# Second norm of a routed MoE layer: root in one step, smaller last groups, no second function table

## The chip, the cores and the metric

One core of one Trainium2 chip runs the kernel. The metric is device time in microseconds (us), the median of several runs. The profile is one profiled execution of the same program. Its engines are PE (TensorE, matmuls; PEld is its weight loads), DVE (VectorE), ACT (ScalarE), POOL (GpSimd) and SP (SyncE, which only issues transfers here).

## The reference, cut to what matters

Four sequences of 1024 tokens of 256 features, float32, go through an attention-like scan and a layer norm, then through a mixture of 8 experts (each token to one), and a second layer norm without scale or shift:

```python
x = _layernorm(x + attention(x), axis=-1)
# ffn: sel = argmax(x @ gate_w.T); rw = sigmoid(max)
# xs = x * rw ; g = xs @ w_gate[e].T ; u = xs @ w_up[e].T
# ffn(x) = (u * silu(g)) @ w_down[e].T
x = _layernorm(x + ffn(x), axis=-1)      # (x - m) / sqrt(v + 1e-5)
```

The change concerns the second norm, in particular `1 / sqrt(v + eps)`, one value for each token.

## The kernel before, in words

The first part (up to about 85 us of the profile) does the scan, the first norm and the routing, and scatters the normalised rows to DRAM, sorted by expert. The second part reads them back in 39 tiles of 128 rows (`ST` = 39: 32 full tiles of tokens and up to 7 padded ones) and is written as a software pipeline: each engine runs its own `ffn_step(t)` in an order written out by hand, and only semaphores tie the engines together. Tile n passes through:

- SP: load of `fr` (24 buffers). The first 13 tiles are listed early, the others after the last rows have been scattered.
- PE, step n-1: two transposes of `fr` into PSUM bank 0 (L1176). One bank serves all tiles, so the transposes of a tile wait until ACT has copied the tile before it out (`fxt_copied`).
- PE, step n: the gate and up product (L1201), waiting for `fxt`. Step n+2: transpose of `hid` (L1183). Step n+3: the down product y (L1192).
- ACT, step n-1: the copy `fxt` (L384), first in the step. Then in the same step the copy `hidt` of an older tile (L390), the `Silu` (L395) of the current one, and last the final normalisation `fout` (L410) of still older tiles, given by `tiles_out`.
- DVE, step n: `hid` (L1020), after the `Silu`. Step n+3: residual `x2p` (L1014), statistics `fst` (L1026) and `fmv` (L1030).
- POOL: one indirect scatter of `fout` to the output for each tile (L512), 39 in all, in order.

The root is taken for a group of tiles together. After the last tile of a group, DVE forms variance plus eps, `fve` (L1033). For the groups up to `late` it then computes the inverse root by itself from an integer guess in eight small instructions, the parts 0 to 7 of `newton`. Each part waits for the one before it. They are spread over two steps: there are four places in a DVE step (before `x2p`, after it, after `hid`, at the end), and one part stands at each. One step later `fnm` (minus mean times root, L1007) is formed, and from that step on ACT's `fout` may run, one tile in a step. For the last three groups ACT computes the root with `Ln` and `Exp` (L403, L405), for which another function table is loaded at t = 39 (L398).

With `done_with(g)` = dw the number of tiles up to the end of group g, the order before is: `fve` at the end of DVE step dw+2, parts 0 to 3 in step dw+3, parts 4 to 7 in step dw+4, `fnm` at the start of step dw+5, and the first `fout` of the group at the end of ACT step dw+5. The groups have 4 tiles eight times, then 3, 2, 1 and 1.

Of the kernel before, what the change touches and what calls it, by code (L numbers as in the profile page):

```python
# [22 lines left out]
def wait(engine, sem, value):  # L23

    if not isinstance(value, int) or value > 0:
        engine.wait_ge(sem, value)


def ssm_attention_then_top1_moe(nc: bass.Bass, x, xt, wdbc, wo, gate_pack, bias_rows, bo, a_tiled, wgu, wdn, out):
    fp32, fp32r, i32 = mybir.dt.float32, mybir.dt.float32r, mybir.dt.int32  # L30
    ALU = mybir.AluOpType
    ACT = mybir.ActivationFunctionType
    X_AXIS = mybir.AxisListType.X

    P = 128
# [14 lines left out]
    ST = TILES + E - 1  # L50
# [5 lines left out]
    GROUP, RG = 4, 6  # L56
# [2 lines left out]
    NA = CUT * NB - (E - 1)  # L59
    SB = ST - NA  # L60

    RES_LAG, NMR_LAG = 3, 6

    ctx = ExitStack()
    with ctx:
        def sb(name, shape, dt=fp32):
            return ctx.enter_context(nc.sbuf_tensor(name, shape, dt))

        def sem(name):
            return ctx.enter_context(nc.semaphore(name))  # L70
# [46 lines left out]
        place, dest_f, dest = sb("place", [P, R1, NB, E]), sb("dest_f", [P, R1, NB]), sb("dest", [P, R1, NB], i32)  # L117
# [14 lines left out]
        x2p = sb("x2p", [P, RP, D])  # L132
        fst, fmv = sb("fst", [P, 2, 6]), sb("fmv", [P, RG, GROUP, 2])
        fve, frs, fnm = sb("fve", [P, RG, GROUP]), sb("frs", [P, RG, GROUP]), sb("fnm", [P, RG, GROUP])
        fln = sb("fln", [P, 3, GROUP])
        fout = sb("fout", [P, RO, D])
        root, square, poly = sb("root", [P, GROUP]), sb("square", [P, GROUP]), sb("poly", [P, GROUP])
        ROOT_GUESS, PARTS, CUBIC = 0x5F3759DF, 8, 0.375 ** 0.5
# [33 lines left out]
        hidt_ready, hidt_copied, y_ready, x2p_ready, fst_ready, fmv_ready = sem("hidt_ready"), sem("hidt_copied"), sem("y_ready"), sem("x2p_ready"), sem("fst_ready"), sem("fmv_ready")  # L172
        fve_ready, fnm_ready, fout_ready = sem("fve_ready"), sem("fnm_ready"), sem("fout_ready")
        ln_ready, rstd_pow_ready, rest_step, list_step = sem("ln_ready"), sem("rstd_pow_ready"), sem("rest_step"), sem("list_step")
        fln_ready, late_frs_ready, newton_ready = sem("fln_ready"), sem("late_frs_ready"), sem("newton_ready")
        out_stored = [sem(f"out_stored{i}") for i in range(RO)]

        sizes = [GROUP] * 8 + [3, 2, 1, 1]
        firsts = [sum(sizes[:g]) for g in range(len(sizes))]

        def group(n):

            g = max(g for g in range(len(sizes)) if firsts[g] <= n)
            return g, g % RG, n - firsts[g], n == firsts[g] + sizes[g] - 1

        def out_step(n):

            return n + sizes[group(n)[0]] + NMR_LAG - 1

        last_step = out_step(ST - 1) + 1  # L190
        tiles_out = {t: [n for n in range(ST) if out_step(n) == t] for t in range(last_step)}
        late = len(sizes) - 3

        def done_with(g):

            return firsts[g] + sizes[g]

        def scattered(engine, chunks):

# [6 lines left out]
        def gu_slot(n):  # L206
            return ps[:, 1 + n % 2, 0:2 * F]

        def stored_before(engine, n):

            if n >= RO:
                engine.wait_ge(out_stored[n % RO], 16 * (n // RO))
# [69 lines left out]
        def _(act):  # L282
# [93 lines left out]
                step(Step(0, n, R1))  # L376

            def ffn_step(t):
                nxt, cur, prev, std = t + 1, t, t - 2, t - RES_LAG - 1
                if 0 <= nxt < ST:  # L380
                    act.wait_ge(fxt_ready, nxt + 1)
                    if nxt >= RT:
                        act.wait_ge(gu_ready, nxt - RT + 1)
                    act.activation(fxt[:, nxt % RT, :, :], ps[:, 0, 0:D].rearrange("p (k t) -> p k t", k=KC), ACT.Copy)\  # L384
                       .then_inc(fxt_copied, 1)
                if 0 <= prev < ST:
                    act.wait_ge(hidt_ready, prev + 1)
                    if prev >= 2:
                        act.wait_ge(y_ready, prev - 1)
                    act.activation(hidt[:, prev % 2, :], ps[:, 3, 0:P], ACT.Copy).then_inc(hidt_copied, 1)  # L390
                if 0 <= cur < ST:
                    act.wait_ge(gu_ready, cur + 1)
                    if cur >= 2:
                        act.wait_ge(hid_ready, cur - 1)
                    act.activation(silu_g[:, cur % 2, :], gu_slot(cur)[:, 0:F], ACT.Silu, scale=fr[:, cur % RF, D:D + 1])\  # L395
                       .then_inc(silu_ready, 1)
                if t == ST:
                    act.preload_act_table_set("natural_log_exp_and_others")  # L398
                if 0 <= std < ST and group(std)[3] and group(std)[0] >= late:
                    g, half, i, _ = group(std)  # L400
                    act.wait_ge(fve_ready, g + 1)
                    act.wait_ge(fout_ready, done_with(g - RG))
                    act.activation(fln[:, g - late, 0:i + 1], fve[:, half, 0:i + 1], ACT.Ln).then_inc(fln_ready, 1)  # L403
                    act.wait_ge(fln_ready, g - late + 1)
                    act.activation(frs[:, half, 0:i + 1], fln[:, g - late, 0:i + 1], ACT.Exp, scale=-0.5).then_inc(late_frs_ready, 1)  # L405
                for old in tiles_out.get(t, ()):
                    g, half, i, _ = group(old)
                    act.wait_ge(fnm_ready, g + 1)
                    stored_before(act, old)
                    act.activation(fout[:, old % RO, :], x2p[:, old % RP, :], ACT.Identity, bias=fnm[:, half, i:i + 1],  # L410
                                   scale=frs[:, half, i:i + 1]).then_inc(fout_ready, 1)
# [108 lines left out]
        def _(dve):  # L520
# [444 lines left out]
            def newton(g, part):  # L965


                half, m = g % RG, sizes[g]
                v, z, a, p, done = fve[:, half, 0:m], root[:, 0:m], square[:, 0:m], poly[:, 0:m], g * PARTS + part
                if part == 0:  # L970
                    dve.wait_ge(fve_ready, g + 1)
                    dve.tensor_scalar(z.bitcast(i32), v.bitcast(i32), -0.5, float(ROOT_GUESS), ALU.mult, ALU.add).then_inc(newton_ready, 1)
                else:
                    dve.wait_ge(newton_ready, done)
                if part in (1, 5):
                    dve.tensor_tensor(a, z, z, ALU.mult).then_inc(newton_ready, 1)
                elif part == 2:
                    dve.scalar_tensor_tensor(a, a, CUBIC, v, ALU.mult, ALU.mult).then_inc(newton_ready, 1)
                elif part == 3:
                    dve.scalar_tensor_tensor(p, a, -1.25 / CUBIC, a, ALU.add, ALU.mult).then_inc(newton_ready, 1)  # L980
                elif part == 4:
                    dve.scalar_tensor_tensor(z, p, 1.875, z, ALU.add, ALU.mult).then_inc(newton_ready, 1)
                elif part == 6:
                    dve.scalar_tensor_tensor(a, a, -0.5, v, ALU.mult, ALU.mult).then_inc(newton_ready, 1)
                elif part == 7:
                    if g >= RG:
                        dve.wait_ge(fout_ready, done_with(g - RG))
                    dve.scalar_tensor_tensor(frs[:, half, 0:m], a, 1.5, z, ALU.add, ALU.mult).then_inc(newton_ready, 1)

            def newton_place(t, place):  # L990

                for g in range(late):
                    part = (t - (done_with(g) - 1) - RES_LAG - 1) * 4 + place
                    if 0 <= part < PARTS:
                        newton(g, part)

            def ffn_step(t):
                cur, res, std = t, t - RES_LAG, t - NMR_LAG
                if 0 <= std < ST and group(std)[3]:
                    g, half, i, _ = group(std)  # L1000
                    if g < late:
                        dve.wait_ge(newton_ready, (g + 1) * PARTS)
                    else:
                        dve.wait_ge(late_frs_ready, g - late + 1)
                    if g >= RG:
                        dve.wait_ge(fout_ready, done_with(g - RG))
                    dve.scalar_tensor_tensor(fnm[:, half, 0:i + 1], fmv[:, half, 0:i + 1, 0], -1.0, frs[:, half, 0:i + 1], ALU.mult, ALU.mult)\  # L1007
                       .then_inc(fnm_ready, 1)
                newton_place(t, 0)
                if 0 <= res < ST:  # L1010
                    dve.wait_ge(y_ready, res + 1)
# [4 lines left out]
                if 0 <= cur < ST:  # L1016
                    dve.wait_ge(silu_ready, cur + 1)
                    if cur >= 2:
                        dve.wait_ge(hidt_ready, cur - 1)
                    dve.scalar_tensor_tensor(hid[:, cur % 2, :], gu_slot(cur)[:, F:2 * F], fr[:, cur % RF, D:D + 1],  # L1020
                                             silu_g[:, cur % 2, :], ALU.mult, ALU.mult).then_inc(hid_ready, 1)
                newton_place(t, 2)
                if 0 <= res < ST:
                    g, half, i, last = group(res)
# [8 lines left out]
                        dve.tensor_scalar(fve[:, half, 0:i + 1], fmv[:, half, 0:i + 1, 1], EPS, None, ALU.add).then_inc(fve_ready, 1)  # L1033
                newton_place(t, 3)

            for t in range(0, ST + NMR_LAG):
                drain(t)
                ffn_step(t)

# [212 lines left out]
```

## Time and profile before

| | before |
|---|---|
| median of 3 runs | 177.89 us (177.55 to 178.17) |
| profiled execution, device time | 177.22 us |
| its span, first to last instruction | 175.5 us |
| PE busy | 146.3 us (83%) |
| DVE busy | 136.1 us (78%) |
| ACT busy | 116.1 us (66%) |
| POOL busy | 85.3 us (49%) |

The profiled execution has 1.72 us outside of its span. Busy shares are averages over all stages, and the stages have different limits.

### The profile page before, as it was taken

What the parts mean: (1) busy time and instruction counts of PE and PEld (TensorE: products, weight loads), DVE (VectorE), ACT (ScalarE), POOL (GpSimd) and SP (SyncE); (2) the same over time, 40 slices, a digit from 0 to 9 for tenths busy, and PEclk for the clock granted to TensorE, in tenths of its full rate; (3) what the DMA queues carried; (4) which work ended last, traced back from release to release, by engine and by line L of the source; (5) the groups of instructions that cost most, each with busy time, mean ns of one, the idle gap of its engine ahead of it and who ended that gap; (6) DMA issues with size and microseconds to landing.
All of it is one profiled execution on the core that took longest, in us unless ns stands there. A gap on an engine that the chain in (4) does not pass through costs nothing.

```text
span 175.5 us, 4043 instructions
## 1 busy us (share of the span) xinstructions
PE 146.3 (83%) x899; PEld 130.8 (75%) x899; DVE 136.1 (78%) x632; ACT 116.1 (66%) x390; POOL 85.3 (49%) x103
## 2 busy tenths in 40 slices
PE   2989999899999998979699999999999999950000
PEld 2879999899898988969579777888888888820000
DVE  3881658999999999898799998888988898994000
ACT  2303767497969695959774937777877877798000
POOL 5002300047474746370676864465665565557730
PEclk9999999999999999999969999999999999985555
DMA  5849999989999994528765562887755111122200
GB/s 182 236 120 324 377 254 313 304 314 276 227 326 243 327 280 130 120 96 181 199 170 151 179 215 76 234 250 198 214 177 147 45 71 68 38 86 89 90 13 0
DMA packets 20796, 32.19 MB, mean 183 GB/s; under 512 B 3103, under 2 KB 15649, under 8 KB 20772
## 3 DMA queue, kind: packets, MB, share of 16 engines
q1 hardware_dynamic: 14992, 18.31, 34.6%
q0 software_dynamic: 4560, 12.62, 24.8%
q10 hardware_dynamic: 1220, 1.00, 2.2%
q8 instruction: 8, 0.13, 0.3%
q14 instruction: 16, 0.13, 0.3%
HBM read 18.11 MB, written 10.53 MB: 163 GB/s over the span
## 4 chain that ended last, share of the span: by engine, by line
PE 66%; DVE 13%; issue 7%; ACT 6%; POOL 3%; POOLq 1%; ACTq 1%; DVEq 0%
PE ps L1070 22%; PE ps L1201 18%; PE ps L1192 9%; PE ps L1176 4%; DVE x1p L640 3%; PE ps L1183 2%; PE ps L1075 2%; POOL out L512 2%; DVE stats L657 2%; PE ps L1109 1%; PE ps L1124 1%; ACT fout L410 1%; PE ps L1057 1%; ACT az L315 1%; ACT rows L323 1%
## 5 line engine op out<-in xcount | busy, mean ns | idle before, releaser
L512 POOL DMA_INDIRECT out<-fout,fr x39 | 38.2, 979 | 25.7 <-issue 17.8
L477 POOL DMA_INDIRECT sorted_rows<-rows,dest x32 | 32.4, 1012 | 34.3 <-ACT rows L323 23.0
L1201 PE MATMUL ps<-w_gu,fxt 128*128 x156 | 41.5, 390 | 0.0
L1201 PEld LDWEIGHTS ps<-w_gu,fxt 128*128 128x128 f32 x156 | 30.2, 196 | 4.1
L1192 PE MATMUL ps<-w_dn,hidt 128*128 x78 | 24.9, 401 | 1.1 <-ACT hidt L390 1.1
L395 ACT ACTIVATE silu_g<-ps,fr 128x128 f32<-128x128 f32 x39 | 14.3, 367 | 16.8 <-PE ps L1201 16.8
L410 ACT ACTIVATE fout<-x2p,fnm,frs 128x256 f32<-128x256 f32 x39 | 22.5, 588 | 0.2 <-DVE fnm L1007 0.2
L304 ACT ACTIVATE az<-ps 128x256 f32<-128x256 f32 x32 | 11.9, 379 | 14.6 <-PE ps L1075 14.6
L323 ACT ACTIVATE rows<-x1p,nmr,rstd 128x256 f32<-128x256 f32 x32 | 18.7, 598 | 0.9 <-DVE nmr L680 0.9
L468 POOL DMA_DIRECT2D xbo<-bo_rows x8 | 8.1, 1016 | 20.2 <-DMA bo_rows<-in_bo 13.3
L1070 PE MATMUL ps<-wz_hi,xh 128*128 128x306 f32 x64 | 16.4, 339 | 0.9 <-DVE wz_lo L564 0.7
L1014 DVE TENSOR_TENSOR x2p<-ps,fr 128x256 f32<-128x256 f32 x39 | 16.3, 417 | 0.3 <-issue 0.3
L1026 DVE BATCH_NORM_STATS2 fst<-x2p 128x6 f32<-128x256 f32 x39 | 16.3, 419 | 0.1
L1020 DVE SCALAR_TENSOR_TENSOR hid<-ps,fr,silu_g 128x128 f32<-128x128 f32 x39 | 13.6, 348 | 3.4 <-ACT silu_g L395 2.8
L1176 PE MATMUL ps<-ident,fr 128*128 128x128 f32 x78 | 15.4, 280 | 0.3 <-ACT fxt L384 0.2
L640 DVE SCALAR_TENSOR_TENSOR x1p<-ps,s_tok,xbo 128x256 f32<-128x256 f32 x32 | 15.3, 480 | 0.4 <-issue 0.3
L384 ACT ACTIVATE fxt<-ps 128x256 f32<-128x256 f32 x39 | 14.5, 371 | 0.5 <-PE ps L1176 0.5
L1070 PE MATMUL ps<-wz_hi,xl 128*128 128x306 f32 x64 | 14.8, 314 | 0.0
L1070 PE MATMUL ps<-wz_lo,xh 128*128 128x306 f32 x64 | 14.8, 313 | 0.0
L1176 PEld LDWEIGHTS ps<-ident,fr 128*128 128x128 f32 x78 | 10.6, 143 | 5.2 <-issue 1.3
L1192 PEld LDWEIGHTS ps<-w_dn,hidt 128*128 128x128 f32 x78 | 11.9, 192 | 2.3 <-issue 1.5
L315 ACT ACTIVATE az<-az 128x256 f32<-128x256 f32 x32 | 13.0, 415 | 0.1
(178 smaller groups left out, 345.3 us busy)
## 6 DMA issues: line engine op xcount, KB each, us to landing
fr<-sorted_rows SPq DMA_DIRECT2D x39, 129.0 KB, 2.7
xts<-in_xt SPq DMA_DIRECT2D x8, 512.0 KB, 9.0
xbo<-in_x SPq DMA_DIRECT2D x8, 512.0 KB, 10.2
xbo<-bo_rows POOLq DMA_DIRECT2D x8, 512.0 KB, 8.0
w_gu<-in_wgu SPq DMA_DIRECT2D x8, 256.0 KB
sorted_rows<-empty_row SPq DMA_DIRECT2D x8, 129.0 KB, 3.0
w_dn<-in_wdn SPq DMA_DIRECT2D x8, 128.0 KB
out<-fout,fr POOLq DMA_INDIRECT x39, 2.4
```

Source lines behind the costliest of these rows:

```text
L315: last = act.activation(az[:, k.slot, b, :], az[:, k.slot, b, :], ACT.Ln, bias=1.0, accum_out=ln_sum[:, k.slot, b:b + 1])
L323: act.activation(rows[:, k.slot, b, 0:D], x1p[:, k.slot, b, :], ACT.Identity, bias=nmr[:, k.slot, b:b + 1], scale=rstd[:, k.slot, b:b + 1] ...
L410: act.activation(fout[:, old % RO, :], x2p[:, old % RP, :], ACT.Identity, bias=fnm[:, half, i:i + 1], scale=frs[:, half, i:i + 1]).then_in ...
L477: pool.indirect_dma_start(sorted_rows[:, :], bass.IndirectOffsetOnAxis(dest[:, k.slot, b:b + 1], axis=0), rows[:, k.slot, b, :], None).the ...
L512: pool.indirect_dma_start(out[:, :], bass.IndirectOffsetOnAxis(fr[:, old % RF, token_col:token_col + 1].bitcast(i32), axis=0), fout[:, old ...
L640: dve.scalar_tensor_tensor(x1p[:, k.slot, b, :], ps[:, 2 + 2 * k.slot + b // 2, b % 2 * D:(b % 2 + 1) * D], s_tok[:, k.slot, b:b + 1], xbo ...
L1014: dve.tensor_tensor(x2p[:, res % RP, :], y_slot(res), fr[:, res % RF, 0:D], ALU.add).then_inc(x2p_ready, 1)
L1026: dve.bn_stats(fst[:, res % 2, :], x2p[:, res % RP, :]).then_inc(fst_ready, 1)
L1070: mm = pe.matmul(dst, xs[:, k.slot, kc, tok], w[:, kc, :], start=(i == 0 and kc == 0), stop=(not bias and i == len(terms) - 1 and kc == KC ...
L1176: tr = pe.transpose(ps[:, 0, kc * P:(kc + 1) * P], fr[:, nxt % RF, kc * P:(kc + 1) * P], ident[:, :])
L1192: pe.matmul(y_slot(old), hidt[:, old % 2, :], w_dn[:, bass.ds(experts[old], 1), :].rearrange("p a n -> p (a n)"), start=True, stop=True).t ...
L1201: mm = pe.matmul(gu_slot(cur), fxt[:, cur % RT, kc, :], w_gu[:, bass.ds(experts[cur], 1), kc, :].rearrange("p a n -> p (a n)"), start=(kc ...
```

## The change

The parts of the root are done in one DVE step, dw+3, with parts 2p and 2p+1 at place p. `NMR_LAG` goes from 6 to 5, so that `fnm` stands at the start of DVE step dw+4 and the first `fout` of a group at the end of ACT step dw+4. Groups are now 4 tiles six times, then 3, 3, 2, 2, 2, 2 and 1 (13 groups in place of 12). All groups use the instructions on DVE, so `Ln`, `Exp` and the table load of L398 go. A tile of a group of 4 is put out in step n+8 (before: n+9), in a group of 3 in n+7, of 2 in n+6, of 1 in n+5.

```diff
-    RES_LAG, NMR_LAG = 3, 6
+    RES_LAG, NMR_LAG = 3, 5
-        sizes = [GROUP] * 8 + [3, 2, 1, 1]
+        sizes = [GROUP] * 6 + [3, 3, 2, 2, 2, 2, 1]
 # ACT, ffn_step
-                if t == ST:
-                    act.preload_act_table_set("natural_log_exp_and_others")
-                if 0 <= std < ST and group(std)[3] and group(std)[0] >= late:
...
-                    act.activation(fln[:, g - late, 0:i + 1], fve[:, half, 0:i + 1], ACT.Ln).then_inc(fln_ready, 1)
-                    act.wait_ge(fln_ready, g - late + 1)
-                    act.activation(frs[:, half, 0:i + 1], fln[:, g - late, 0:i + 1], ACT.Exp, scale=-0.5).then_inc(late_frs_ready, 1)
 # DVE, newton
                 if part == 0:
                     dve.wait_ge(fve_ready, g + 1)
+                    wait(dve, newton_ready, done)
 # DVE, newton_place
-                for g in range(late):
-                    part = (t - (done_with(g) - 1) - RES_LAG - 1) * 4 + place
-                    if 0 <= part < PARTS:
-                        newton(g, part)
+                for g in range(len(sizes)):
+                    if t == done_with(g) + RES_LAG:
+                        newton(g, 2 * place)
+                        newton(g, 2 * place + 1)
 # DVE, ffn_step
-                if 0 <= std < ST and group(std)[3]:
-                    g, half, i, _ = group(std)
-                    if g < late:
-                        dve.wait_ge(newton_ready, (g + 1) * PARTS)
-                    else:
-                        dve.wait_ge(late_frs_ready, g - late + 1)
+                for g in range(len(sizes)):
+                    if t != out_step(firsts[g]):
+                        continue
+                    half, i = g % RG, sizes[g] - 1
+                    dve.wait_ge(newton_ready, (g + 1) * PARTS)
-            for t in range(0, ST + NMR_LAG):
+            for t in range(0, last_step):
```

## Rows read from the trace of the kernel before

**Rows 1.** Busy time by engine, even part of the tile pipeline: PE, PEld, DVE, ACT, POOL, PEclk, DMA, GB/s

```profile
107.00:152.70 45.70, 45.68 (x248) 39.08 (x248) 40.14 (x182) 35.88 (x112) 27.02 (x28) 1.00 0.48 143
```

**Rows 2.** Timeline of PE: gate and up products of steps 9 to 12

```profile
104.55 1.03 PE L1201 MATMUL ps<-w_gu,fxt 128*128 x4
...
106.18 1.03 PE L1201 MATMUL ps<-w_gu,fxt 128*128 x4
...
108.13 1.03 PE L1201 MATMUL ps<-w_gu,fxt 128*128 x4
...
110.04 1.03 PE L1201 MATMUL ps<-w_gu,fxt 128*128 x4
```

**Rows 3.** Timeline of POOL: scatters of tiles 30 and 38 (start, duration)

```profile
157.46 0.98 POOL L512 DMA_INDIRECT out<-fout,fr  x1 [1.10 <-ACT fout L410]
...
167.73 0.98 POOL L512 DMA_INDIRECT out<-fout,fr  x1 [0.30 <-issue]
```

**Rows 4.** Timeline of ACT: an undisturbed step

```profile
145.53 0.37 ACT L395 ACTIVATE silu_g<-ps,fr 128x128 f32<-128x128 f32 x1 [0.33 <-PE ps L1201]
145.80 0.59 ACT L410 ACTIVATE fout<-x2p,fnm,frs 128x256 f32<-128x256 f32 x1
146.29 0.37 ACT L384 ACTIVATE fxt<-ps 128x256 f32<-128x256 f32 x1
```

**Rows 5.** Timeline of DVE: a step without parts of the root

```profile
106.07 0.42 DVE L1014 TENSOR_TENSOR x2p<-ps,fr 128x256 f32<-128x256 f32 x1
106.41 0.34 DVE L1020 SCALAR_TENSOR_TENSOR hid<-ps,fr,silu_g 128x128 f32<-128x128 f32 x1
106.67 0.42 DVE L1026 BATCH_NORM_STATS2 fst<-x2p 128x6 f32<-128x256 f32 x1
107.12 0.18 DVE L1030 BATCH_NORM_AGGREGATE fmv<-fst 128x2 f32<-128x6 f32 x1
107.22 0.39 DVE L1014 TENSOR_TENSOR x2p<-ps,fr 128x256 f32<-128x256 f32 x1
```

**Rows 6.** Timeline of DVE: small instructions of which each reads the one before

```profile
102.93 0.17 DVE L972 TENSOR_SCALAR root<-fve 128x4 int32<-128x4 int32 x1
...
108.58 0.17 DVE L1033 TENSOR_SCALAR fve<-fmv 128x4 f32<-128x4 f32 x1
108.78 0.17 DVE L972 TENSOR_SCALAR root<-fve 128x4 int32<-128x4 int32 x1
...
110.48 0.13 DVE L980 SCALAR_TENSOR_TENSOR poly<-square 128x4 f32<-128x4 f32 x1
110.65 0.17 DVE L982 SCALAR_TENSOR_TENSOR root<-poly,root 128x4 f32<-128x4 f32 x1
```

**Rows 7.** Timeline of DVE, ACT and PE's weight loads around the first group's output

```profile
105.62 0.37 ACT L395 ACTIVATE silu_g<-ps,fr 128x128 f32<-128x128 f32 x1 [0.82 <-PE ps L1201]
...
105.99 0.16 DVE L1007 SCALAR_TENSOR_TENSOR fnm<-fmv,frs 128x4 f32<-128x4 f32 x1
...
106.19 0.60 ACT L410 ACTIVATE fout<-x2p,fnm,frs 128x256 f32<-128x256 f32 x1 [0.20 <-DVE fnm L1007]
...
106.70 0.36 ACT L384 ACTIVATE fxt<-ps 128x256 f32<-128x256 f32 x1
...
107.17 0.20 PEld L1176 LDWEIGHTS ps<-ident,fr 128*128 128x128 f32 x2 [0.37 <-issue]
```

**Rows 8.** Timeline of DVE and ACT: a step in which the root is ready ahead

```profile
145.38 0.16 DVE L1007 SCALAR_TENSOR_TENSOR fnm<-fmv,frs 128x4 f32<-128x4 f32 x1
...
145.93 0.35 DVE L1020 SCALAR_TENSOR_TENSOR hid<-ps,fr,silu_g 128x128 f32<-128x128 f32 x1
```

**Rows 9.** Timeline of DVE and ACT at the end of the pipeline

```profile
154.13 0.35 DVE L1020 SCALAR_TENSOR_TENSOR hid<-ps,fr,silu_g 128x128 f32<-128x128 f32 x1
...
154.77 1.28 ACT L398 ACT_TABLE_LOAD   x1
156.07 0.60 ACT L410 ACTIVATE fout<-x2p,fnm,frs 128x256 f32<-128x256 f32 x1
```

More of the change, by code:

```diff
@@ L134, in ssm_attention_then_top1_moe @@
         fve, frs, fnm = sb("fve", [P, RG, GROUP]), sb("frs", [P, RG, GROUP]), sb("fnm", [P, RG, GROUP])
-        fln = sb("fln", [P, 3, GROUP])
         fout = sb("fout", [P, RO, D])
@@ L174, in ssm_attention_then_top1_moe @@
         ln_ready, rstd_pow_ready, rest_step, list_step = sem("ln_ready"), sem("rstd_pow_ready"), sem("rest_step"), sem("list_step")
-        fln_ready, late_frs_ready, newton_ready = sem("fln_ready"), sem("late_frs_ready"), sem("newton_ready")
+        newton_ready = sem("newton_ready")
         out_stored = [sem(f"out_stored{i}") for i in range(RO)]
-        sizes = [GROUP] * 8 + [3, 2, 1, 1]
+        sizes = [GROUP] * 6 + [3, 3, 2, 2, 2, 2, 1]
         firsts = [sum(sizes[:g]) for g in range(len(sizes))]
@@ L184, in group, with done_with @@
             return g, g % RG, n - firsts[g], n == firsts[g] + sizes[g] - 1
+        def done_with(g):
+            return firsts[g] + sizes[g]
         def out_step(n):
@@ L191, in ssm_attention_then_top1_moe @@
         tiles_out = {t: [n for n in range(ST) if out_step(n) == t] for t in range(last_step)}
-        late = len(sizes) - 3
-        def done_with(g):
-            return firsts[g] + sizes[g]
         def scattered(engine, chunks):
@@ L378, in ffn_step @@
             def ffn_step(t):
-                nxt, cur, prev, std = t + 1, t, t - 2, t - RES_LAG - 1
+                nxt, cur, prev = t + 1, t, t - 2
                 if 0 <= nxt < ST:
@@ L396, in ffn_step @@
                        .then_inc(silu_ready, 1)
-                if t == ST:
-                    act.preload_act_table_set("natural_log_exp_and_others")
-                if 0 <= std < ST and group(std)[3] and group(std)[0] >= late:
-                    g, half, i, _ = group(std)
-                    act.wait_ge(fve_ready, g + 1)
-                    act.wait_ge(fout_ready, done_with(g - RG))
-                    act.activation(fln[:, g - late, 0:i + 1], fve[:, half, 0:i + 1], ACT.Ln).then_inc(fln_ready, 1)
-                    act.wait_ge(fln_ready, g - late + 1)
-                    act.activation(frs[:, half, 0:i + 1], fln[:, g - late, 0:i + 1], ACT.Exp, scale=-0.5).then_inc(late_frs_ready, 1)
                 for old in tiles_out.get(t, ()):
@@ L990, in newton_place @@
             def newton_place(t, place):
-                for g in range(late):
-                    part = (t - (done_with(g) - 1) - RES_LAG - 1) * 4 + place
-                    if 0 <= part < PARTS:
-                        newton(g, part)
+                for g in range(len(sizes)):
+                    if t == done_with(g) + RES_LAG:
+                        newton(g, 2 * place)
+                        newton(g, 2 * place + 1)
             def ffn_step(t):
-                cur, res, std = t, t - RES_LAG, t - NMR_LAG
-                if 0 <= std < ST and group(std)[3]:
-                    g, half, i, _ = group(std)
-                    if g < late:
-                        dve.wait_ge(newton_ready, (g + 1) * PARTS)
-                    else:
-                        dve.wait_ge(late_frs_ready, g - late + 1)
+                cur, res = t, t - RES_LAG
+                for g in range(len(sizes)):
[3 more added lines that the diff above has]
+                    dve.wait_ge(newton_ready, (g + 1) * PARTS)
                     if g >= RG:
```

## The prediction

> **What bounds the kernel now.** I read first the busy time by stage, then the chain of work that ended last, then the timelines of the single engines. From 107 to 152.7 us PE has no gap (45.68 of 45.70 us busy, granted clock 1.00), while DVE has 40.14 and ACT 35.88 [rows 1]. The chain runs along PE in this stretch too. A step takes 1.63 us when nothing disturbs it (gate and up products of steps 9 and 10, 104.55 and 106.18 [rows 2]). After the last product the tail is POOL's: the scatters of tiles 30 to 38 start at 157.46 to 167.73, one each 1.28 us [rows 3]. What follows the last one (7.77 us to the end of the span, 1.72 us outside of it) does not change.
>
> PE's lead hangs on ACT in one place. In an undisturbed step ACT runs `Silu` at 145.53, `fout` 0.27 later, and the next `fxt` copy 0.49 after that [rows 4]. The next transposes wait for that copy, as bank 0 is single. So a late `fout` is a late PE. The profile shows this once, at the first group's output: the `Silu` stands at 105.62 and `fout` only at 106.19, 0.30 late, as `fnm` came at 105.99; the copy follows at 106.70 and the weight load of the transposes at 107.17 [rows 7]. That PE step takes 1.95 us in place of 1.63 (106.18 to 108.13 [rows 2]). 0.30 late at `fout` cost 0.32 at PE. The step behind it (108.13 to 110.04 [rows 2]) lost 0.28 to the load of `fr` 13, which the view of waits names.
>
> In all later groups the root is ready ahead: `fnm` 145.38, and ACT would need it 0.20 before a `fout` at 145.80 [rows 4, 8]. `hid` starts 0.40 after its `Silu` when DVE is in time (145.53, 145.93 [rows 4, 8]).
>
> **The change, part by part.** *DVE's step.* Without parts of the root: `x2p` to `hid` 0.34, to `fst` 0.26, to `fmv` 0.45, to the next `x2p` 0.10, together 1.15 us [rows 5]. That leaves 0.48 of 1.63. A small instruction that nobody behind it needs costs 0.07 to 0.08 (`fnm` 105.99 to `x2p` 106.07 [rows 5, 7]). One that reads the one before starts after that one's whole duration and some 0.03 to 0.04 more: `fve` to `root` 0.20 at a duration of 0.17, `poly` to `root` 0.17 at 0.13 [rows 6]. I take 0.20 inside a pair, 0.17 and 0.21 as bounds. Before, a large instruction lay between nearly all parts, and eight parts cost two steps 0.38 each.
>
> With all parts in one step, from `hid` of step dw+2 in time (0.00): `fst` 0.27, `fmv` 0.72, `fve` 0.93, part 0 1.14, part 1 1.35, `x2p` 1.43, part 2 1.77, part 3 1.96, `hid` 2.03. Due was 1.63, so it is 0.40 late. Part 4 2.30, part 5 2.50, `fst` 2.57, `fmv` 3.02, part 6 3.12, part 7 3.31, `fnm` 3.48, `x2p` 3.56, `hid` 3.90, which is 0.63 late (due 3.27). The next plain steps win 0.48 each, so a group of 4 is in time again at its next `fve`. PE transposes a `hid` behind the product of the next step, which ends about when the next `Silu` starts (145.53 + 1.63 = 147.16), and `hid` has ended at 145.93 + 0.35 = 146.28 [rows 4, 8]: 0.88 ahead, so 0.63 late is hidden there.
>
> *The wait at `fout`.* ACT wants `fout` of step dw+4 at 3.27 - 0.40 + 0.27 = 3.14. `fnm` at 3.48 plus 0.20 allows 3.68. It is 0.54 late, and behind it in ACT's queue stand `fxt`, `hidt` and the next `Silu`; for `fxt` waits PE. By the case above I charge 0.50 a group. Bounds: 0.38 (pairs at 0.17) and 0.65 (0.21, all gaps a little longer). The groups that end at tiles 8, 12, 16, 20 and 24 pay it: 5 x 0.50 = 2.5 us.
>
> The Trainium skill (VectorE: DVE Perf Modes, The DRAIN you can't avoid) says that chaining instructions without semaphores saves nothing, as the next one waits for the pipe to empty anyway. By it a dependent neighbour costs what an independent one does, and the pairing would be free. The rows speak against it here (0.17 to 0.20 against 0.08 [rows 5 to 7]); what it would make of the time is the second rival.
>
> *First group.* DVE is behind already: part 0 at 102.93 [rows 6]. `fnm` comes 2.34 later, 105.27, and `fout` 105.47, where `Silu` of step 8 (one step before 105.62, so 103.99) allows 104.26. Then `fxt` at 105.96, its weight load 0.47 later at 106.43, and the product 0.96 behind that (107.17 to 108.13 [rows 2, 7]): 107.39 in place of 106.18, 1.21 late. The 0.32 and about 0.28 that the next two steps lost go away, since `fnm` is past and `fr` 13 has landed. Net 0.6.
>
> *Groups of 3 and 2.* In step 31 ACT has two `fout` (tiles 23 and 24), 0.49 more ahead of the next `fxt`, by the same price 0.45. Groups of 3 fit DVE just about. A group of 2 doesn't: two DVE steps take 3.90 where PE gives 3.27. `hid` of step 34 before was at 154.13 - 4 x 1.635 = 147.59 [rows 9]. After: + 0.6 + 2.5 + 0.45, and 0.24 late by itself (0.40 + 0.63 - 0.40 at two groups, less what the stall gives back), 151.4. Two groups on, `hid` of step 38 is at 151.4 + 2 x 3.90 = 159.2. Before 154.13: 5.1 us late.
>
> *Tail.* From there DVE alone sets it. `fnm` of (34,35) follows 3.3 us behind `hid`; then two steps without `hid` to `fnm` of (36,37): parts 8 instructions 1.5, two each of `x2p` to `fst` (0.46, the latter reads the former, or 0.34 + 0.20 + 0.07 with a pair between), `fst` to `fmv` 0.46, and two `fve`, 3.8 in all. That is 7.1 behind `hid`, 166.3. `fout` +0.20, its duration 0.59, and 0.79 more to the scatter (156.07 + 0.60 to 157.46 [rows 3, 9]): tile 36 at 167.9, 37 and 38 each 1.28 later, 170.4. Tile 38's own root, eight parts with nothing between (1.5 us), ends behind (36,37) early enough: `fout` 38 could be scattered at 169.4. Before: 167.73. So +2.7.
>
> *Table load.* 1.28 us at 154.77, `fout` of tile 30 right behind it [rows 9]. Without it that scatter could be up to 1.28 earlier; together with the earlier output steps this is why the tail from `hid` 38 to the last scatter shrinks from 13.6 to 11.2. This gain of 2.4 us is in the sum.
>
> *Sum.* +5.1 (of which PE's stalls 3.5, DVE alone 1.6) - 2.4 = +2.7 us on 177.22, or 179.9. The profiled execution lies 0.67 below the median of the runs, so against 177.89 I say 180.6. With pairs at 0.17 the same working gives +1.4 (179.3), with the upper bounds +4.1 (182.0).
>
> **The rivals.** *Late root, but PE keeps its pace.* For it: ACT idles 0.33 us in a step, ahead of `Silu` [rows 4]. Against: the one late `fout` shown was paid in full [rows 2, 7]. Then only DVE's own lateness from step 34 counts: 147.59 + 0.47 + 7.8 = 155.9, last scatter 167.1, -0.6: 177.3.
> *Pairs are nearly free (ends faster).* At 0.08 inside a pair a group saves about 0.42 of DVE; `fout` is some 0.1 late, the five groups cost 0.5 or less, the first 0.25, two steps of a pair of tiles 3.47. `hid` 38 comes at 155.9, the last scatter about 10.2 behind: 166.1, -1.6, 176.3. It decides below about 0.12 inside a pair. The floor, scatter of tile 32 in tile 29's place and 1.28 for each of six more, is -4.6.
> *Between.* Pairs at 0.14 or so: stall of 0.2 a group, and tail gain cancel: 177.9.
> *Clock falls.* The first group's stall of about 1.2 us, or repeated gaps, could lower TensorE's granted clock. For it: it is 0.5 behind the last product (before, PE is idle there), and in the rows it is 1.00 as long as PE is dense [rows 1]. Each step at the lower level adds up to 1.63; one or two steps, 183.
>
> **How the numbers follow.** A measurement can tell about 0.3% (0.53 us) from no change. Forecast 0.66 (own range 179.3 to 182.0), PE keeps its pace 0.08 (half of it within 0.3%), pairs nearly free 0.13, between 0.07, clock 0.06. Slower 0.72, same 0.11, faster 0.17. The range 177.3 to 182.6 takes in the forecast, the between case and the first rival.
>
> **What would show it.** Right: `fout` idle for `fnm` once a group, some 0.5 us, and the PE step two later longer by as much (about 2.1 us); step length 1.63 in all others; no `Silu` or `hid` late for more than two steps in a group of 4; DVE without idle time from step 34; about 11 us from `hid` 38 to the last scatter; last three scatters 1.28 apart, those before in pairs with gaps. Wrong: PE without gaps from step 12 to 30 (first or second rival, told apart by part 0 to part 1 at 0.2 or 0.08), or products at half clock. The likeliest error is in DVE's gaps, which enter five times through ACT and once more in the tail.

## The result, and the profile after

The changed kernel takes 180.72 us (median of 4 runs, 180.06 to 181.03), the kernel before 178.03 (4 runs, 177.55 to 178.64). The ratio is 1.0162, 95% interval 1.0124 to 1.0200: slower by 2.7 us. Forecast was 180.6 in a range of 177.3 to 182.6.

The two profiled executions lie further apart: spans of 175.5 and 179.0 us, device times of 177.22 and 180.71. The execution before had been a quick one. So the sum of the prediction, which went from one profile to the other, has to be held against +3.5 us and not against +2.7; this is taken up below.

First the waits of the changed kernel from 107 to 150 us (who waited for whom: us in all, times, longest), where the kernel before had none at `fout`:

```profile
ACT silu_g L393 <- PE ps L1190: 9.3, 18, 0.9
...
DVE hid L1009 <- ACT silu_g L393: 4.2, 5, 0.8
...
ACT fout L399 <- DVE fnm L996: 2.3, 5, 0.5
PE ps L1165 <- ACT fxt L382: 1.4, 6, 0.3
```

Five times `fout` waited for `fnm`, and in this stretch PE waited for no `hid`. Five is the number of groups of 4 after the first. The gate and up products of PE give the steps (start, duration); these are 12 to 18:

```profile
110.74 1.03 PE L1190 MATMUL ps<-w_gu,fxt 128*128 x4
...
112.38 1.03 PE L1190 MATMUL ps<-w_gu,fxt 128*128 x4
...
114.57 1.03 PE L1190 MATMUL ps<-w_gu,fxt 128*128 x4
...
116.19 1.03 PE L1190 MATMUL ps<-w_gu,fxt 128*128 x4
...
117.83 1.03 PE L1190 MATMUL ps<-w_gu,fxt 128*128 x4
...
119.45 1.03 PE L1190 MATMUL ps<-w_gu,fxt 128*128 x4
...
121.72 1.03 PE L1190 MATMUL ps<-w_gu,fxt 128*128 x4
```

Steps of 1.63 us as before [rows 2], and every fourth one long: 2.19, 2.27, 2.20, 2.21 and 2.19 us up to the products of steps 14, 18, 22, 26 and 30. DVE in the steps that lead to the first long one (timeline; answers to [rows 5, 6]):

```profile
108.95 0.35 DVE L1009 SCALAR_TENSOR_TENSOR hid<-ps,fr,silu_g 128x128 f32<-128x128 f32 x1 [0.84 <-ACT silu_g L393]
...
109.88 0.17 DVE L1022 TENSOR_SCALAR fve<-fmv 128x4 f32<-128x4 f32 x1
110.09 0.17 DVE L962 TENSOR_SCALAR root<-fve 128x4 int32<-128x4 int32 x1
110.29 0.16 DVE L966 TENSOR_TENSOR square<-root 128x4 f32<-128x4 f32 x1
110.37 0.42 DVE L1003 TENSOR_TENSOR x2p<-ps,fr 128x256 f32<-128x256 f32 x1
...
110.98 0.35 DVE L1009 SCALAR_TENSOR_TENSOR hid<-ps,fr,silu_g 128x128 f32<-128x128 f32 x1
...
112.43 0.16 DVE L996 SCALAR_TENSOR_TENSOR fnm<-fmv,frs 128x4 f32<-128x4 f32 x1
...
112.85 0.34 DVE L1009 SCALAR_TENSOR_TENSOR hid<-ps,fr,silu_g 128x128 f32<-128x128 f32 x1
```

A part that reads the one before, and waits for its semaphore, starts 0.20 later; an instruction that doesn't read it starts 0.08 later. What ACT and PE's weight loads make of it (answers to [rows 4, 7]):

```profile
111.81 0.37 ACT L393 ACTIVATE silu_g<-ps,fr 128x128 f32<-128x128 f32 x1 [0.34 <-PE ps L1190]
112.63 0.60 ACT L399 ACTIVATE fout<-x2p,fnm,frs 128x256 f32<-128x256 f32 x1 [0.46 <-DVE fnm L996]
113.14 0.36 ACT L382 ACTIVATE fxt<-ps 128x256 f32<-128x256 f32 x1
```
```profile
113.61 0.20 PEld L1165 LDWEIGHTS ps<-ident,fr 128*128 128x128 f32 x2 [0.62 <-issue]
```

`fout` starts 0.82 behind its `Silu` in place of 0.27, which is 0.55 late. The weight load of the transposes stood at 111.41 in the step before, so it was due at 113.04 and is 0.57 late.

At the end DVE sets the pace. From 156 us on PE's weight loads do wait for `hid`, three times, 2.7 us in all. POOL's last scatters stand in pairs with gaps (answers to [rows 3]), ahead of them the last `hid` and the last `fnm` of a pair:

```profile
159.71 0.34 DVE L1009 SCALAR_TENSOR_TENSOR hid<-ps,fr,silu_g 128x128 f32<-128x128 f32 x1
...
167.08 0.16 DVE L996 SCALAR_TENSOR_TENSOR fnm<-fmv,frs 128x2 f32<-128x2 f32 x1
```
```profile
164.85 0.98 POOL L501 DMA_INDIRECT out<-fout,fr  x1 [1.71 <-ACT fout L399]
166.14 0.98 POOL L501 DMA_INDIRECT out<-fout,fr  x1 [0.30 <-issue]
168.67 0.98 POOL L501 DMA_INDIRECT out<-fout,fr  x1 [1.55 <-ACT fout L399]
169.96 0.98 POOL L501 DMA_INDIRECT out<-fout,fr  x1 [0.30 <-issue]
171.24 0.98 POOL L501 DMA_INDIRECT out<-fout,fr  x1 [0.30 <-issue]
```

The last one starts at 171.24 in place of 167.73.

### The profile page after: what moved, and what is told of

It reads as the page before. It is cut to its first block, busy times and chain, and to the rows that moved or that the text cites. A ratio compares the mean times of both kernels' runs of the same rounds, so it can differ in the third digit from the quotient of the medians.

```text
span 179.0 us, 4084 instructions
## 1 busy us (share of the span) xinstructions
PE 147.6 (82%) x899; PEld 129.5 (72%) x899; DVE 142.4 (80%) x666; ACT 113.8 (64%) x383; POOL 85.3 (48%) x103
## 4 chain that ended last, share of the span: by engine, by line
PE 42%; DVE 32%; issue 11%; ACT 8%; POOL 2%; POOLq 1%; ACTq 0%; DVEq 0%
PE ps L1059 22%; DVE fst L1015 4%; PE ps L1190 4%; DVE hid L1009 4%; PE ps L1181 3%; DVE x1p L629 3%; DVE x2p L1003 3%; PE ps L1064 2%; PE ps L1165 2%; ACT fxt L382 2%; DVE fmv L1019 2%; DVE stats L646 2%; ACT silu_g L393 1%; PE ps L1113 1%; ACT rows L321 1%
## 5 line engine op out<-in xcount | busy, mean ns | idle before, releaser
L1190 PE MATMUL ps<-w_gu,fxt 128*128 x156 | 40.1, 380 | 0.0
L1190 PEld LDWEIGHTS ps<-w_gu,fxt 128*128 128x128 f32 x156 | 29.3, 190 | 4.0
L1181 PE MATMUL ps<-w_dn,hidt 128*128 x78 | 25.4, 408 | 0.7 <-DVE x2p L1003 0.7
L1165 PEld LDWEIGHTS ps<-ident,fr 128*128 128x128 f32 x78 | 9.9, 141 | 8.4 <-issue 5.6
L1059 PE MATMUL ps<-wo_hi,xh 128*128 128x256 f32 x64 | 13.1, 286 | 0.0
```

The costliest lines, as they stand in the source:

```text
L1059: mm = pe.matmul(dst, xs[:, k.slot, kc, tok], w[:, kc, :], start=(i == 0 and kc == 0), stop=(not bias and i == len(terms) - 1 and kc == KC ...
L1165: tr = pe.transpose(ps[:, 0, kc * P:(kc + 1) * P], fr[:, nxt % RF, kc * P:(kc + 1) * P], ident[:, :])
L1181: pe.matmul(y_slot(old), hidt[:, old % 2, :], w_dn[:, bass.ds(experts[old], 1), :].rearrange("p a n -> p (a n)"), start=True, stop=True).t ...
L1190: mm = pe.matmul(gu_slot(cur), fxt[:, cur % RT, kc, :], w_gu[:, bass.ds(experts[cur], 1), kc, :].rearrange("p a n -> p (a n)"), start=(kc ...
```

## The experiments

Each kernel is compared with the kernel before, run on the same chip in the same rounds. The medians of the kernel before in the sets were 178.03 us (beside the changed kernel), 177.65 (fout_last, lag6, old_groups, spread), 178.69 (no_table, two_banks, spread_banks) and 178.01 (act_delay, spread_again, spread_last), so medians of different sets are not compared. The ratio is an estimate over the runs and not exactly the quotient of the two medians. Positions within a profile are good to about 1.5 us between profiles: spread and spread_again are the same code, and their `hid` 38 lies 1.5 us apart.

| kernel | median, us | ratio to before (95%) | its profile: hid 38, last scatter |
|---|---|---|---|
| changed kernel | 180.72 | 1.0162 (1.0124 to 1.0200) | 159.71, 171.24 |
| fout_last | 178.31 | 1.0046 (1.0019 to 1.0072) | 156.38, 167.91 |
| lag6 | 178.54 | 1.0039 (1.0009 to 1.0069) | 156.15, 169.10 |
| old_groups | 180.21 | 1.0142 (1.0104 to 1.0179) | 159.38, 170.91 |
| act_delay | 179.62 | 1.0071 (1.0041 to 1.0101) | 156.99, 170.58 |
| two_banks | 181.00 | 1.0121 (1.0072 to 1.0169) | 160.27, 171.80 |
| no_table | 177.59 | 0.9951 (0.9919 to 0.9984) | 154.20, 167.02 |
| spread | 176.16 | 0.9944 (0.9910 to 0.9978) | 154.12, 165.62 |
| spread_again | 176.72 | 0.9935 (0.9908 to 0.9962) | 155.63, 167.13 |
| spread_banks | 177.04 | 0.9902 (0.9869 to 0.9936) | 155.17, 166.67 |
| spread_last | 175.83 | 0.9884 (0.9829 to 0.9940) | 155.26, 166.81 |

**fout_last: the same work on DVE, `fout` behind the copies.** In ACT's `ffn_step(t)`:

```diff
+                for old in tiles_out.get(t - 1, ()):   # behind hidt, ahead of Silu
+                    ...
                 if 0 <= cur < ST:
                     act.wait_ge(gu_ready, cur + 1)
...
-                for old in tiles_out.get(t, ()):       # behind Silu
-                    ...
```

> The changed kernel with one edit: on ScalarE the final normalisations of a step stand one half step later, behind the two copies of the next step and ahead of its Silu. DVE's instructions and their order are those of the changed kernel. My theory (the late fnm holds the fxt copy, and PE waits for that copy): fout is then wanted 0.76 us later than before, fnm is there in time, and the 0.56 to 0.64 us that PE lost in steps 14, 18, 22, 26 and 30 are gone; steps 10 to 34 all take 1.63 to 1.7 us. What stays is DVE's own surplus in the groups of 2. Hid 38 at about 156.3, last scatter 11.5 later, 167.8: as before within 0.5 us, 177.5 to 178.7. Rival (DVE's paired instructions themselves are the cause, through hid, and the wait at fout is only a symptom): PE's long steps stay and the time stays at 180.7.

The five long steps are 1.83, 1.67, 1.68, 1.67 and 1.81 us. Products of steps 13 to 15 in its timeline of PE:

```profile
111.24 1.03 PE L1190 MATMUL ps<-w_gu,fxt 128*128 x4
...
113.07 1.03 PE L1190 MATMUL ps<-w_gu,fxt 128*128 x4
...
114.69 1.03 PE L1190 MATMUL ps<-w_gu,fxt 128*128 x4
```

Two of the five are 0.2 us longer than the 1.63 to 1.7 that was expected; no `fout` waited for `fnm` there, and what holds them is not settled. The time falls from 1.62% over the kernel before to 0.46% (0.8 us, a little more than the 0.5 expected), with not one instruction of DVE moved. The rival, in which DVE's pairs cost PE directly, falls for the groups of 4. hid 38 and the last scatter came where they were expected (156.4, 167.9). The product of step 30 stands at 139.40, in the kernel before at 139.58, but the last `hid` is 2.2 us later than there: what is left arises behind step 30, in the groups of 3 and 2, where DVE has more than a step's work.

**lag6: `fnm` one step later.**

```diff
-    RES_LAG, NMR_LAG = 3, 5
+    RES_LAG, NMR_LAG = 3, 6
```

> The changed kernel with NMR_LAG set back from 5 to 6: fnm and fout one step later, the root still all in one DVE step, groups and function tables as in the changed kernel. My theory: the wait at fout is gone from group 1 on (fnm one step later, when DVE has caught up), PE's steps 12 to 30 are 1.63 us. Against that, all outputs come one step later in the tail, and DVE alone still sets its pace there: hid 38 about 156.6, last scatter 12.7 later, 169.3; 179.0 to 180.0. Rival (all in one step on DVE is itself what PE pays): 180.7 or more, long PE steps stay.

Ratio 1.0039; between 107 and 150 us no `fout` waits for `fnm`. The steps up to the products of 11 and 12 are 1.81 and 1.82 us, all others up to that of step 33 are 1.62 to 1.69. The next one is 2.12, as ACT has two `fout` in a step there. The root is still made in one DVE step and costs PE nothing in these steps. The time is 0.5 us below the lower end of what was expected. The last scatter stood at 169.1, as worked out (169.3); as a ratio 179.0 to 180.0 would be 1.005 to 1.011 on the 178.03 they were worked out from, and the interval reaches to 1.0069. How much of the later output the tail gives back is not settled.

**act_delay: only a late `fout`.** In the kernel before:

```diff
+                if t in (13, 17, 21, 25, 29):
+                    act.activation(wd_copy[:, :], wz[:, 0, 0:D], ACT.Copy)
                 for old in tiles_out.get(t, ()):
```

> The kernel before with one more instruction in ScalarE steps 13, 17, 21, 25 and 29, ahead of fout: a Copy of a 128x256 SBUF tile into a spare one, which nobody reads (some 0.3 to 0.4 us of ACT time). DVE, the groups and the root are those of before. This prices a late fout alone, without any change on DVE. My theory (what ACT is late at fout, PE pays in its second step after, since the transposes wait for the fxt and hidt copies): PE steps 15, 19, 23, 27 and 31 take 1.9 to 2.1 us in place of 1.63, 1.5 to 2 us in all, of which the tail gives nothing back: 1.3 to 2.0 us over before. Rival (ACT, 78% busy in this stretch with 0.33 us idle ahead of each Silu, takes it in its slack): steps of 1.63 and the time of before within 0.3%.

The copy holds `fout` back by 0.30 (timeline of ACT), and PE's second step after takes 1.98 (121.43 to 123.41, the products of steps 18 and 19):

```profile
120.87 0.37 ACT L395 ACTIVATE silu_g<-ps,fr 128x128 f32<-128x128 f32 x1 [0.34 <-PE ps L1203]
121.14 0.41 ACT L407 ACTIVATE wd_copy<-wz 128x256 f32<-128x256 f32 x1
121.44 0.59 ACT L412 ACTIVATE fout<-x2p,fnm,frs 128x256 f32<-128x256 f32 x1
```
```profile
121.43 1.03 PE L1203 MATMUL ps<-w_gu,fxt 128*128 x4
122.45 0.41 PE L1178 MATMUL ps<-ident,fr 128*128 128x128 f32 x2
...
123.41 1.03 PE L1203 MATMUL ps<-w_gu,fxt 128*128 x4
```

The steps up to 23, 27 and 31 are 1.94 each. The one up to 15 is 1.78, shorter than expected, but the step ahead of it took 1.79 without a wait that the profile names, and the two lost 0.31 together. So 0.30 costs 0.31 to 0.35: ACT's 0.33 us of idle time ahead of `Silu` buys nothing, because it lies behind the copies. 0.71% is 1.3 us, the steps add up to 1.6, which the interval (0.7 to 1.8 us) holds. The rival falls. This is the price of a late `fout` with DVE untouched.

**old_groups: the changed kernel with the groups of before.**

```diff
-        sizes = [GROUP] * 6 + [3, 3, 2, 2, 2, 2, 1]
+        sizes = [GROUP] * 8 + [3, 2, 1, 1]
```

> The changed kernel with the groups of before (eight of 4, then 3, 2, 1, 1); root in one step in pairs, NMR_LAG 5, no second table. Tells what the smaller groups are worth beside the pairs. My theory: seven groups pay 0.56 to 0.64 at PE plus 0.7 for the first, about 4.8 us up to hid 38 (158.9); DVE is in time between them; the last scatter some 10.8 later, 169.7: 179.6 to 180.6. Long PE steps now also at 34. Rival (the groups of 2 are the main cost): 178.5 or less.

Long steps now also at 34 and 38 (2.36 and 2.24 us). The ratio's interval holds the changed kernel's 1.0162: the smaller groups are not what makes it slower, and the rival falls. They trade two stalls at PE against DVE's surplus. The tail was expected 10.8 us long and took 11.5 (159.38 to 170.91), as in the changed kernel.

**two_banks: take away what PE waits for.** The `fout` wait stays; PE gets a second PSUM bank for the transposes of `fr`, and ACT's `fxt` copy reads the same one.

```diff
+        def bank_of(n):
+            return 4 if n > 8 and n % 2 else 0
...
-                        pe.wait_ge(fxt_copied, nxt)
+                        pe.wait_ge(fxt_copied, nxt - (nxt > 8))
...
-                        tr = pe.transpose(ps[:, 0, kc * P:(kc + 1) * P], fr[...], ident[:, :])
+                        tr = pe.transpose(ps[:, bank_of(nxt), kc * P:(kc + 1) * P], fr[...], ident[:, :])
```

> The changed kernel with the transposes of the tiles alternating between PSUM banks 0 and 4 from tile 9 on, so that PE no longer waits for the fxt copy of the tile just before. DVE and ACT unchanged, so fnm is as late and fout waits as long as in the changed kernel. My theory: the long PE steps 14, 18, 22, 26 and 30 fall from 2.2 to about 1.9 us, for the hidt copy, which stands behind the same fout, still comes some 0.2 to 0.3 late for the down product; 179.0 to 179.8. Rival A (the fxt copy is the only tie): steps of 1.63, 177.9 to 178.5. Rival B (PE waits for hid from DVE, not for ACT): 180.7.

My theory missed here, and rival A as well: the ratio, 1.0121, has the changed kernel's 1.0162 in its interval. Steps 18, 22, 26 and 30 are still 2.20, 2.17, 2.12 and 2.24 us. Step 14 takes 1.80 and says little: PE had just lost 0.4 to a load of `fr`, and `fout` was only 0.16 late. The timeline of PE at step 18 shows where it stands now:

```profile
120.04 1.03 PE L1194 MATMUL ps<-w_gu,fxt 128*128 x4
120.90 0.38 PE L1169 MATMUL ps<-ident,fr 128*128 128x128 f32 x2
121.48 0.30 PE L1176 MATMUL ps<-ident,hid 128*128 128x128 f32 x1 [0.19 <-ACT hidt L392]
...
122.24 1.03 PE L1194 MATMUL ps<-w_gu,fxt 128*128 x4
```

The transposes of `fr` are in time, but the transpose of `hid` right behind them has one bank too (bank 3) and waits for the `hidt` copy, which stands behind the same `fout`. Undisturbed it starts 0.22 behind them (119.28 and 119.50 one step earlier), which would have been 121.12, so it is 0.36 late at 121.48. From there to the next product 0.76 pass in place of 0.54, and the step is 0.57 too long. The time alone would also fit rival B, but the `hid` in question had ended at 120.85, before it was wanted (DVE's `hid` at 120.51, 0.34 long), and the wait is put down to `hidt`. Two ties lead from `fout` to PE. With the `fxt` tie loosened the `hidt` tie alone costs nearly the whole; the reverse was not run.

**no_table: the second table alone.** Kernel before with its groups and spread root, the last three groups (`paired`) on DVE in pairs with their output a step earlier, no table load at t = 39. The edit is shown against the changed kernel:

```diff
-    RES_LAG, NMR_LAG = 3, 5
+    RES_LAG, NMR_LAG = 3, 6
...
-        sizes = [GROUP] * 6 + [3, 3, 2, 2, 2, 2, 1]
+        sizes = [GROUP] * 8 + [3, 2, 1, 1]
...
-            return n + sizes[group(n)[0]] + NMR_LAG - 1
+            g = group(n)[0]
+            return n + sizes[g] + NMR_LAG - 1 - paired(g)
...
-                    if t == done_with(g) + RES_LAG:
+                    late_by = t - done_with(g) - RES_LAG
+                    if not paired(g) and 0 <= late_by < 2:
+                        newton(g, 4 * late_by + place)
+                    elif paired(g) and late_by == 0:
+                        newton(g, 2 * place)
+                        newton(g, 2 * place + 1)
```

> The kernel before with the second function table taken out and nothing else of the change on the busy part: groups 4 x 8, 3, 2, 1, 1; the first nine groups spread over two steps with NMR_LAG 6 as before; the last three (tiles 35 and 36, 37, 38), which had Ln and Exp, get the eight instructions on DVE in pairs and their outputs a step earlier, after PE's last product. My theory: the table load held back tile 30's scatter, and with it the row of nine scatters at 1.28 us each; without it the row starts at 156.7 in place of 157.5: 0.8 us less, 176.8 (176.3 to 177.3). Rival A (the load lies beside other work): 177.65. Rival B (DVE's eight dependent instructions at 0.2 us each are longer than Ln and Exp, and become the new wait of the last tile): 178 or more.

0.49% faster, 0.9 us, and tile 30's scatter starts 1.28 behind tile 29's, where it was 2.08 before (155.38 to 157.46 [rows 3]). First the scatter of tile 29 in the kernel before, then those of tiles 29 and 30 here:

```profile
155.38 0.98 POOL L512 DMA_INDIRECT out<-fout,fr  x1 [0.65 <-issue]
```
```profile
155.45 0.98 POOL L506 DMA_INDIRECT out<-fout,fr  x1 [0.69 <-ACT fout L404]
156.73 0.98 POOL L506 DMA_INDIRECT out<-fout,fr  x1 [0.30 <-issue]
```

Of the load's 1.28 us 0.8 lay on the way that ends last. The last groups' earlier output is part of the same edit, but in both kernels the scatters from tile 30 on follow each other every 1.28 us to the end, so that only the start of the row counts. Both rivals fall. The expected 176.8 was meant beside 177.65; as a ratio it is 0.995, which is what was measured.

**spread, spread_again: keep the groups and the missing table, undo the pairs.** The root takes two steps and `NMR_LAG` is 6, but for the last two groups, for which PE has no products left; the edit is that of no_table with the changed kernel's groups.

> The changed kernel with the root spread over two steps again, one part at a place, and NMR_LAG 6, for all groups but the last two (tiles 36 and 37, tile 38), which keep pairs and the earlier output; groups of 4, 3 and 2 and no second table as in the changed kernel. My theory: DVE's step with parts costs 1.53 us again, two steps of a group of 2 about 3.27 to 3.5, so PE keeps 1.63 a step except where ACT has two fout in a step. Hid 38 at about 154.9, the last scatter about 165.3, so 2.4 us less than before: 175.2 to 176.2. Rival (smaller groups load DVE so much that PE waits, or the tail stays with POOL's 1.28 a scatter): 177.5 or more.

> The kernel 'spread' a second time, beside 'spread_last' on one chip, since 'spread' and 'spread_banks' lay 0.4% apart on different chips with intervals that overlap. 0.9 to 1.3% below before by its trace (last scatter 2.1 us earlier); 0.56% was measured the first time.

Both times it is faster than the kernel before, by 0.56% and 0.65%. Behind step 12 the one long step is that with two `fout` (2.10 and 2.24 us). This is the version without the stalls: 1.6% over the kernel before becomes 0.6% under it. But the gain was expected at 2.4 us and measured at 1.0, and the second time at 0.9 to 1.3% and measured at 0.65% (the interval reaches 0.92%). The second trace ends later (last scatter 167.1) for the same code, so a part of what the first one promised was the spread between profiles.

**spread_banks and spread_last.** spread with the two banks, and spread with the order of fout_last.

> The kernel 'spread' (root over two steps but for the last two groups, smaller groups, no second table) with the two PSUM banks for the transposes as well. My theory: its one long step left, where ACT has two fout (2.10 us), becomes 1.63, and so does the one after the first group that waited for the fxt copy; hid 38 about 0.5 earlier, and the last scatter with it unless the tail is POOL's alone: 175.7, 0.3 to 0.6 below 'spread'. Rival (the tail is tied to DVE and POOL, a gain at PE is given back there): the same as 'spread', 176.2.

> The kernel 'spread' with ScalarE's order of 'fout_last' (the final normalisations behind the copies of the next step). My theory: the step with two fout no longer holds PE (2.10 falls to 1.8), at the price of a Silu 0.15 us later in each step, which hid's lead of 0.88 over its transpose hides; but fout itself comes 0.8 us later in the tail for the tiles that wait for nothing else. Hid 38 about 0.3 earlier than in 'spread', last scatter the same or 0.3 earlier: 0.8 to 1.2% below before. Rival (the later fout holds POOL's row of scatters back): slower than 'spread' by 0.3 us or more.

spread_banks keeps its step of 2.12 us, as the second tie says, so what was expected of the banks missed; its ratio's interval overlaps those of spread and spread_again. spread_last has no step over 1.63 us behind the one that waits for `fr`, and the lowest ratio of all, 0.9884. Its interval overlaps that of spread_again on the same chip, so that the order adds to the gain is likely from the trace and not shown by the times.

## Why the prediction was right, and which terms were off

*DVE's step.* From a `hid` in time (108.95) the prediction had `fve` 0.93, part 0 1.14, part 1 1.35, `x2p` 1.43, `hid` 2.03, `fnm` 3.48, `hid` 3.90. The trace has 0.93, 1.14, 1.34, 1.42, 2.03, 3.48 and 3.90. The 0.20 for a dependent neighbour, read from rows 6, carried over nearly unchanged: the four pairs took 0.20, 0.19, 0.19 and 0.17. The Trainium skill (VectorE: DVE Perf Modes, The DRAIN you can't avoid) says that the next instruction does not start until the pipe is empty and that the semaphore costs nothing extra. That the pairing would then be free was the prediction's own step from it, and it does not hold for these instructions of four columns: 0.17 to 0.20 behind a neighbour that is read, 0.08 behind one that isn't. The same section says that a next instruction that is not held starts earlier, with which the 0.08 agrees.

*`hid` late, but hidden.* Right: 0.63 late, and PE waited for ACT, not for it; fout_last and lag6 leave it late, and their steps in the groups of 4 are 1.62 to 1.69, but for two of 1.8 in fout_last.

*The wait at `fout`.* Predicted 0.54 late, measured 0.55 (112.63 against 111.81 + 0.27). fout_last and lag6 take the wait away, each in its own way, and act_delay makes one without DVE. The way on to PE was told incompletely: the prediction named the `fxt` copy; two_banks shows the `hidt` copy behind it as a second tie, which costs 0.49 to 0.61 a step by itself.

*Its price, a term too small.* Charged 0.50 a group, measured 0.58 on average (2.9 us for the five, forecast 2.5). The one case in the rows cost 0.32 for 0.30, act_delay 0.31 to 0.35 for 0.30; nothing spoke for charging less than the lateness.

*First group.* Product of step 10 at 107.48, 1.30 late (forecast 1.21), step 12 at 110.74, 0.70 late (forecast 0.6). As forecast, half was taken back where the kernel before had waited for `fnm` and `fr`.

*Two `fout` in a step:* 0.50 at step 33 (forecast 0.45). *Last `hid`:* 159.71, forecast 159.2.

*Tail.* 11.5 us from there to the last scatter, forecast 11.2. The rest is one gap of 0.27 between the end of an `fve` (160.80) and its part 0 (161.07). What made it is not known. It is not in the later groups, but fout_last, lag6, two_banks, spread and spread_again have one of 0.26 to 0.30 at the same place. The timeline shows no other idle time of DVE from step 34 on, as forecast.

*Sum.* From profile to profile +3.5, forecast +2.7: short by 0.4 in the stalls of the groups, 0.1 in the first, 0.3 in the tail. That 180.6 and the median of 180.72 agree so closely owes something to luck, since the profile before was 0.8 below the median of its four runs, and the sum was put on a median. The sign and the mechanism are shown, and the size of the sum to within a quarter.

*Rivals.* That PE keeps its pace falls with the five long steps and with act_delay. That pairs are nearly free, and the case between, with 0.14 inside a pair, fall with DVE's timeline. The granted clock stayed at 1.00 from 107 to 156.5 us.

## What to carry to other kernels

In a pipeline written out by hand, an instruction that waits costs what stands behind it in its engine's queue: one early output step (`fout`) held back two copies that the busiest engine needed, and with the same work put behind the copies under a third of the loss was left (1.62% to 0.46%). Idle time of an engine is slack only where it lies ahead of the work that others wait for. Eight tiny dependent DVE instructions cost two steps 0.38 us each with a large one between nearly all of them, and about 1.5 us back to back. Here packing them did no harm in the last two or three groups, behind PE's last products (spread, no_table); whether it gains anything there was not run by itself.

## What the runs showed of the hardware that was not expected

The same code differed by 1.5 us between profiled executions (175.09 us for spread, 176.62 for spread_again), and the kernel before by 1 us between sets of runs on different chips (177.65 to 178.69), more than the 0.3% that its first three runs suggested. One thing that differed between profiles is TensorE's granted clock at the start of the tile pipeline: PE idled 1.38 us ahead of 87.70 in the kernel before and 1.35 ahead of 87.85 in the changed one, and the four products of step 1 took 1.79 us in the one and 1.11 in the other (first the line of the kernel before, then that of the changed one):

```profile
88.45 1.79 PE L1201 MATMUL ps<-w_gu,fxt 128*128 x4
```
```profile
88.57 1.11 PE L1190 MATMUL ps<-w_gu,fxt 128*128 x4
```

The granted clock was 0.50 from 90 to 92 us before (the 1.2 GHz level), and 1.00 throughout 85 to 107 after (2.4 GHz). What set the one apart from the other is not shown. It decided nothing here: the product of step 3 stood 0.61 later in the kernel before (93.67 against 93.06), that of step 8 at 102.93 and 103.00.
